# Attention with separate PSUM slots for the two consumers, and the softmax division behind the packing

**Profiler page.** One profiled execution on the slowest core, in us unless ns is written; L12 is line 12 of the kernel. 1 busy time (PEld: TensorE's weight loads), 2 busy tenths in 40 slices (PEclk: granted clock), 3 DMA queues, 4 the chain that ended last, 5 costly groups with the idle time before them and its releaser, 6 DMA issues. The chain is left out here.

```text
span 1858.4 us, 25370 instructions
## 1 busy us (share of the span) xinstructions
PE 1341.5 (72%) x9073; PEld 699.1 (38%) x9073; DVE 1253.6 (67%) x3124; ACT 679.0 (37%) x820; POOL 526.3 (28%) x388
## 2 busy tenths in 40 slices
PE   2676867777677786778876664545447998999996
PEld 2432611112311113325554443323324556655565
DVE  8567388884788856675537466996997875434443
ACT  0243125666156673244423241331332211334431
POOL 6344025001030003332306452763762700000000
PEclk9765769999789997658996766556557999799998
DMA  5422601000500003311043613003003200000000
GB/s 174 117 59 53 138 10 55 7 7 9 114 4 7 7 7 84 83 34 31 1 91 80 137 31 74 1 9 71 1 10 111 80 1 12 1 1 12 12 13 12
DMA packets 57854, 81.71 MB, mean 44 GB/s; under 512 B 18557, under 2 KB 29058, under 8 KB 57474
## 3 DMA queue, kind: packets, MB, share of 16 engines
q1 hardware_dynamic: 43906, 55.09, 11.6%
q10 hardware_dynamic: 10272, 13.47, 4.1%
q0 software_dynamic: 3552, 11.54, 2.1%
HBM read 52.05 MB, written 17.25 MB: 37 GB/s over the span
## 5 line engine op out<-in xcount | busy, mean ns | idle before, releaser
L1041 ACT ACTIVATE area<-psum 128x1024 f32<-128x1024 f32 (+1 forms) x352 | 346.0, 1028 | 371.8 <-PE psum L707 312.9
L1324 DVE TENSOR_REDUCE mhalves<-psum 128x2 f16<-128x1024 f32 x256 | 307.0, 1224 | 37.9 <-PE psum L653 32.2
L734 PE MATMUL psum<-area,vs 128*32 128x512 f32 (+1 forms) x1408 | 232.2, 740 | 9.9 <-ACT area L1041 5.3
L707 PE MATMUL psum<-qs,ks 49*128 49x512 f16 (+1 forms) x640 | 139.4, 447 | 67.2 <-DVE mhalves L1324 25.5
L1660 POOL TENSOR_SCALAR vare<-mv 128x8 f32<-128x8 f32 x16 | 4.0, 248 | 588.5 <-DVE mv L1277 524.9
L653 PE MATMUL psum<-ks,qs 49*128 49x512 f16 x512 | 108.4, 423 | 74.1 <-ACT area L1041 49.6
L518 PE MATMUL psum<-ht,wm 128*128 128x512 f16 x576 | 133.4, 394 | 14.3 <-ACT area L1065 8.4
L695 PE MATMUL psum<-identf,vs 128*77 128x128 f32 x256 | 63.7, 428 | 99.1 <-POOL vs L1724 99.1
L707 PEld LDWEIGHTS psum<-qs,ks 49*128 49x128 f16 (+1 forms) x640 | 32.0, 104 | 260.6 <-issue 117.2
L1696 POOL MEMSET qs<- 1x4096 uint32 x10 | 35.0, 3504 | 329.0 <-PE psum L707 312.2
L1326 DVE TENSOR_REDUCE m<-psum 128x8 f16<-128x616 f32 (+1 forms) x96 | 88.2, 934 | 47.7 <-PE psum L661 46.9
(11 more groups left out here) (207 smaller groups left out, 2428.9 us busy)
## 6 DMA issues: line engine op xcount, KB each, us to landing
scratch<-area SPq DMA_DIRECT2D x28, 512.0 KB, 5.3
ht<-onorm SPq DMA_DIRECT2D x288, 32.0 KB, 2.0
qs<-scratch SPq DMA_DIRECT2D x60, 128.0 KB, 4.1
qs<-scratch ACTq DMA_DIRECT2D x60, 128.0 KB, 4.4
ks<-scratch SPq DMA_DIRECT2D x24, 128.0 KB, 4.0
ks<-scratch ACTq DMA_DIRECT2D x24, 128.0 KB, 6.7
stage<-in_L_xcond_w_m_dram POOLq DMA_DIRECT2D x12, 256.0 KB, 3.4
stage<-in_L_xcond_e_w_dram POOLq DMA_DIRECT2D x12, 256.0 KB, 3.1
```

What stands on the lines that cost most here:

```text
L707: mm = pe.matmul(sl[k][0:nk, j * 512:(j + 1) * 512], ks[lo:lo + HALF, 2 * p + j, at_:at_ + nk], qs[lo:lo + HALF, p, qh * 512:(qh + 1) * 51 ...
L734: mm = pe.matmul(o[32 * c:32 * c + 32, :], vs[0:nk, vt, 2 * p + j, :], e[qh][0:nk, j, :], start=(kt == 0), stop=(kind != "self" or kt == T ...
L1041: act.activation(pr[0:nk, n % RP, :], src[0:nk, :], ACT.Exp, scale=SCALE).then_inc(free(("s", a, b, i)), 1)
L1324: dve.tensor_reduce(mhalves[:, p % 2, n, :, t:t + 1], src, AX.X, ALU.max, negate=True).then_inc(free(("p1", a, b, p, u)), 1)
```

**Starting point.**

- time, median of 3 (lowest to highest): 1858.04 us (1855.57 to 1864.97)
- the profiled execution: time, span: 1860.17 us, 1858.4 us
- granted TensorE clock, mean: 0.802 of full speed
- TensorE matmul busy: 1341.5 us (72%)
- VectorE busy: 1253.6 us (67%)
- ScalarE busy: 679.0 us (37%)
- GpSimd busy: 526.3 us (28%)

**Computes.**

```python
scores = jnp.einsum('bhqd,bhkd->bhqk', q, k) * scale
attn = jax.nn.softmax(scores, axis=-1)
out = jnp.einsum('bhqk,bhkd->bqhd', attn, v).reshape(B, L, H)
x = x + gate * (out @ W_proj + b_proj)
```

**Patch.**

- PSUM: the first pass has two slots of 1024 columns to itself ("first"). The second pass has three of 512 ("half"), and ScalarE exponentiates a step in two halves. One slot of 512 holds the result of a pair, where there were two.
- A pair's result is copied out of PSUM by ScalarE, not normalized. SyncE packs it as before; two more DMAs a pair, issued by ScalarE, collect its sums in a compact tile (8 rows of 512 for each half of the queries and each half of the heads).
- After the projections of the next call, once for each call, VectorE takes the reciprocal of the compact tile (128x512), TensorE spreads the rows over 128 partitions with a matrix of ones and zeros (four matmuls), and VectorE multiplies the packed result by them (two products of 128x1024 from PSUM). The output projection waits for these.

Long lines of the diff are kept, and the forms for the other kinds of attention are cut.

```diff
-        turned = area[:, 7168:8192]
+        sums = area[:, 7680:8192]
+        spread = router_s[:].rearrange("p b n -> p (b n)")[:, 0:P]
...
-        sl = [psum[:, k, :] for k in range(4)] + [psum[:, 2, 512:1024]]
+        sl = [psum[:, k, :] for k in range(4)] + [psum[:, 2, 512:1024], psum[:, 3, 0:512], psum[:, 3, 512:1024], psum[:, 2, 0:512]]
...
-            elif k == "third":
-                k = (0, 1, 3)[turn_of[0]]
-                turn_of[0] = (turn_of[0] + 1) % 3
...
+            elif k == "first":
+                k = turn_of[0]
+                turn_of[0] = 1 - k
+            elif k == "half":
+                k = 4 + half_of[0]
+                half_of[0] = (half_of[0] + 1) % 3
...
-                    k = open_slot(pe, ("s", a, b, i), "third")
...
+                    for j in range(2):
+                        lo = 64 * j
+                        k = open_slot(pe, ("s", a, b, i, j), "half")
...
+                        else:
+                            at_ = kt * P if kind == "self" else b * S
+                            mm = pe.matmul(sl[k][0:nk, :], ks[lo:lo + HALF, 2 * p + j, at_:at_ + nk],
                                            qs[lo:lo + HALF, p, qh * 512:(qh + 1) * 512], start=True, stop=True)
-                    mm.then_inc(sem(f"full{k}"), 1)
+                        mm.then_inc(sem(f"full{k}"), 1)
...
-                        open_slot(pe, ("o", a, b, p), 2 + 2 * (p % 2), signals=False)
+                        open_slot(pe, ("o", a, b, p), 7, signals=False)
...
-                    o = sl[2 + 2 * (p % 2)][:, 0:512]
+                    o = sl[7]
...
-                for g in range(2):
-                    pe.wait_ge(sem(f"pack{g}"), at(f"pack{g}", a, b, HP - 2 + g))
+                pe.wait_ge(sem("spread"), at("spread", 3))
+                pe.wait_ge(sem("inverse"), at("inverse", a, b))
+                for c in range(CC):
+                    k = open_slot(pe, ("inv", a, b, c))
+                    for qh in range(2):
+                        lo = 64 * qh + 32 * c
+                        mm = pe.matmul(sl[k][:, qh * 512:(qh + 1) * 512], spread[lo:lo + 8, :], sums[lo:lo + 8, :], start=True, stop=True)
+                    mm.then_inc(sem(f"full{k}"), 1)
+                for c in range(CC):
+                    emptied(pe, ("inv", a, b, c))
                 for g in range(2):
                     k = open_slot(pe, ("post", a, b, g))
...
+                def out_copy(p):
+
+                    act.wait_ge(sem("pv"), at("pv", a, b, (p + 1) * per - 1))
+                    gn = group_no[(a, b, p)]
...
+                    if gn > 1:
+                        before = next(k for k, v in group_no.items() if v == gn - 2)
+                        act.wait_ge(sem(f"pack{p % 2}"), at(f"pack{p % 2}", *before))
+                        act.wait_ge(sem(f"sums{p % 2}"), at(f"sums{p % 2}", *before))
+                    act.activation(onorm[:, (p % 2) * 512:(p % 2) * 512 + 512], sl[7], ACT.Identity
+                                   ).then_inc(free(("o", a, b, p)), 1)
+
+                def sums_out(p):
+
+                    emptied(act, ("o", a, b, p))
+                    if p == 0 and (a, b) in (("x0", 0), ("w2", 0)):
+                        act.wait_ge(sem("sumset"), at("sumset", a))
...
+                    for qh in range(2):
+                        row, lo = 64 * qh + 32 * (p // 4) + 2 * (p % 4), (p % 2) * 512
+                        act.dma_start(sums[row:row + 2, :], onorm[64 * qh + D:64 * qh + 64:32, lo:lo + 512]
+                                      ).then_inc(sem(f"sums{p % 2}"), mark(f"sums{p % 2}", a, b, p, by=16))
...
+                def copies(i):
+
+                    if per == 2 and i >= 4:
+                        out_copy(i // 2 - 2) if i % 2 == 0 else sums_out(i // 2 - 2)
+                    elif per > 2 and i >= per and i % per in (2, 3):
+                        out_copy(i // per - 1) if i % per == 2 else sums_out(i // per - 1)
+
+                def last_copies():
+
+                    for p in (HP - 2, HP - 1) if per == 2 else (HP - 1,):
+                        out_copy(p)
+                        sums_out(p)
...
-                    src = filled(act, ("s", a, b, i))
+                    for j in range(2):
+                        src = filled(act, ("s", a, b, i, j))
+                        to = pr[0:nk, n % RP, j * 512:(j + 1) * 512]
...
+                        else:
+                            act.activation(to, src[0:nk, 0:512], ACT.Exp, scale=SCALE).then_inc(free(("s", a, b, i, j)), 1)
...
-                        act.activation(pr[0:nk, n % RP, :], src[0:nk, :], ACT.Exp, scale=SCALE).then_inc(free(("s", a, b, i)), 1)
+                    copies(i)
+                last_copies()
...
-                def normalize(p, part):
-
-
-                    gn = group_no[(a, b, p)]
-                    tv = turned[:, (p % 2) * 512:(p % 2) * 512 + 512]
...
-                        dve.transpose(onorm[:, (p % 2) * 512:(p % 2) * 512 + 512], tv).then_inc(sem("on"), mark("on", a, b, p))
-                        return
-                    dve.wait_ge(sem("pv"), at("pv", a, b, (p + 1) * per - 1))
-                    if gn > 1:
...
-                    dve.transpose(tv, sl[2 + 2 * (p % 2)][:, 0:512]).then_inc(free(("o", a, b, p)), 1)
-                    emptied(dve, ("o", a, b, p))
-                    tq = tv.rearrange("p (q d) -> p q d", d=32)
-                    linked(dve.reciprocal(rec[:, 0:16], tq[:, :, D]))
-                    linked(dve.tensor_tensor(tq[:, :, 0:D], tq[:, :, 0:D], rec[:, 0:16].unsqueeze(2).to_broadcast([P, 16, D]), ALU.mult))
...
-                    if per == 2 and i >= 4:
-                        normalize(p - 2, i % 2)
-                    elif per > 2 and p and i % per in (2, 3):
-                        normalize(p - 1, i % per - 2)
-                for q in (HP - 2, HP - 1) if per == 2 else (HP - 1,):
-                    for part in range(2):
-                        normalize(q, part)
...
+            def divide(a, b):
+
+                for g in range(2):
+                    dve.wait_ge(sem(f"sums{g}"), at(f"sums{g}", a, b, HP - 2 + g))
+                dve.reciprocal(sums, sums).then_inc(sem("inverse"), mark("inverse", a, b))
+                cuts = ((0, SHIFT, L - SHIFT), (L - SHIFT, 0, SHIFT)) if ATT[a]["kind"] == "win" else ((0, 0, L),)
+                for g in range(2):
+                    dve.wait_ge(sem(f"pack{g}"), at(f"pack{g}", a, b, HP - 2 + g))
+                for c in range(CC):
+                    src = filled(dve, ("inv", a, b, c))
+                    for lo, to, n in cuts:
+                        mm = dve.tensor_tensor(ht[:, b, c, to:to + n], src[:, lo:lo + n], ht[:, b, c, to:to + n], ALU.mult)
+                    mm.then_inc(free(("inv", a, b, c)), 1)
...
-                    sp.wait_ge(sem("on"), at("on", a, b, p))
+                    emptied(sp, ("o", a, b, p))
+                    if p == 0 and update_left(a, b):
+                        filled(sp, ("post", *update_left(a, b)))
```

More of the change, by code:

```diff
@@ L201, in build @@
     marks = marks or {}
-    seen, count, ring, turn_of = {}, {}, [0], [0]
+    seen, count, ring, turn_of, half_of = {}, {}, [0], [0], [0]
     sched = schedule(stop)
@@ L287, in build @@
         psum = ctx.enter_context(nc.psum_tensor("psum", [P, 4, SLOT], F32))
-        sl = [psum[:, k, :] for k in range(4)] + [psum[:, 2, 512:1024]]
+        sl = [psum[:, k, :] for k in range(4)] + [psum[:, 2, 512:1024], psum[:, 3, 0:512], psum[:, 3, 512:1024], psum[:, 2, 0:512]]
+        parts = {2: (7, 4), 3: (5, 6)}
+        whole_of = {part: k for k, two in parts.items() for part in two}
         n_split = sum(2 * (1 + (ATT[s[1]]["kind"] in ("self", "win"))) if s[0] == "proj" else 2
@@ L322, in open_slot @@
                 ring[0] = (ring[0] + 1) % 4
[L323 to L326, removed]
-            elif k == "third":
-                k = (0, 1, 3)[turn_of[0]]
-                turn_of[0] = (turn_of[0] + 1) % 3
-            elif k == 4 and "whole" in seen:
-                pe.wait_ge(sem("free2"), seen.pop("whole"))
+            elif k == "first":
[4 more added lines that the diff above has]
+                half_of[0] = (half_of[0] + 1) % 3
+            for part in parts.get(k, ()):
+                if seen.pop(("part", part), 0):
+                    pe.wait_ge(sem(f"free{part}"), seen[("opened", part)])
+                seen[("whole", part)] = 1
+            if k in whole_of:
+                seen[("part", k)] = 1
+                if seen.pop(("whole", k), 0):
+                    pe.wait_ge(sem(f"free{whole_of[k]}"), seen[("opened", whole_of[k])])
             n = seen.get(("opened", k), 0)
@@ L391, in stack_in, with update_left @@
                     eng.dma_start(dst, src).then_inc(sem(name), mark(name, a, b, by=16))
+        def update_left(a, b):
+            if b:
+                return (a, b - 1, 1)
+            i = calls.index((a, b))
+            if not i:
+                return None
```

(104 more changed lines are left out.)

1 line of the change is left out of this document (removed).

**Outcome.** Slower: a run takes 5.9% more time than it did.

The kernel became slower: 1972.07 us (median; 1968.7 to 1974.85) against 1858.55 us for the kernel before on the same chip, a ratio of 1.0589 (95% interval 1.0563 to 1.0616). The profiled execution spans 1970.3 us, 111.9 us more than the 1858.4 us of before.

A forecast was written before the change was run, and what follows sets the result against it. It took s1's engines to wait on shared slots, VectorE to bind once it had its own, and VectorE to be nearly full in t2. Sum: -36 - 30 - 22 + 6 + 30 = -52 us, 1806 us; range 1770 to 1848.

The forecast's parts named there:

- 36 + 30 + 22 - 6: Gains forecast in the calls: s1 36 us, t2 30, x0, x1 and w2 22, less 6 lost in s1's last steps.
- The division mostly hidden between the calls: All ten calls: 5 to 9 us each added, mostly hidden where queries and keys are awaited, not before an MLP; 30 us charged.
- Slots of their own take VectorE to its limit: s1 beside the first pass: a pair of steps falls from 2.89 to 2.55 us, VectorE binding; 18 us a call, 36 in all.
- The steps without a first pass: Last steps of an s1 call, where ScalarE alone binds: the split loses some 3 us a call.
- Splitting the exponential: s1: each split costs ScalarE a second fixed part; 512 columns take about 0.58 us, four halves 2.3 us a pair.
- In t2 nearly all of the normalization comes off the path: t2, VectorE busy 24.55 of 25 us: normalization of 18 us a call leaves it, saving 30 us for both calls.
- x0, x1 and w2 gain 20 to 25 us: Six calls: normalization leaves VectorE, but TensorE and the single result slot keep back about half; 20 to 25 us gained.
- the strongest way to slower: Division on the path in all ten calls (+85 us), s1 still at 2.89 us a pair: about 1875 us; slower at all 0.10.

**Why the prediction was wrong.**

I forecast 1806 us, 52 less; it became 1972 us. The main cause of the measured outcome is the place of the division in the engines' programs: it stands behind the projections of the next attention, TensorE waits there for VectorE, and the stretches between the calls grew by 109.8 us (92.3 of them between two attentions) of the 111.9 us that the profiled execution became longer. With the division left out the kernel took 1852.3 us; with the same division put ahead of the projections where an attention follows, 1874.03 us against 1972.07 (the kernel before took 1863.09 beside these two runs).

That is why the kernel became slower. Of the 166 us between forecast and result it makes up about 80, since I had charged 30 for the division; the rest are gains that did not come. By the forecast the calls were to become 82 us shorter (36 + 30 + 22 - 6); they became 2.1 us longer.

- **The division mostly hidden between the calls, 30 us in all. Wrong, and the costliest step: 110 us.** I had priced the parts fairly (5 to 9 us a call of work; the reciprocal was 3.34 us, within the 0.7 to 4 that I allowed). I took for granted that TensorE has a long wait between two calls for queries and keys. It had 0.5 to 4.3 us in six of the eight stretches between two attentions and none for them in the other two, 18.6 us in all. Between the calls of s1 it ran projections and output projection in one go at the full clock, and the next first pass followed within about half a microsecond. And I didn't follow VectorE's program: the reciprocal could have run as soon as its sums were there, but began 31 us after they were sent, behind evictions that wait for TensorE, ScalarE and DMA. The price between the calls of s1 was thus a wait of 9.0 us, 2.1 of spreading, 2.6 until the products were done and 2.0 for a slower output projection.
- **Slots of their own take VectorE to its limit at 2.55 us a pair of steps in s1, 36 us. It held in part, for less, and was given back.** A pair took 2.67 us instead of 2.89 in the steady stretch, and up to the end of its first pass a call gained 6.9 us, not 18. VectorE did not become the limit: it still stood 0.30 us in each pair waiting for TensorE, which stops 0.32 us between two halves of a step, since three halves hold only a step and a half. (The 2.59 us that I took for VectorE's work before were two reductions of 1.23 us and a stop between them.) The steps without a first pass went from 1.83 to 2.45 us a pair, where three slots had held three whole steps: 6.6 us a call, which I had put at 3. The two calls of s1 together took 426.2 us instead of 426.9. Splitting the exponential was cheaper than I thought (four halves in 2.07 us, not 2.3). In the steps without a first pass it cost 0.24 us of the 0.62; the other 0.38 are ScalarE's wait for TensorE.
- **In t2 nearly all of the normalization comes off the path, 30 us. Half: 14 us.** The window I read was full of searches and had no normalization in it. Only four of the eight pairs of a call were normalized beside the search, which became 7.8 us a call shorter; the other four came behind it.
- **x0, x1 and w2 gain 20 to 25 us. Wrong: they lost 16.9 us** (287.3 us instead of 270.4). They gained 14.4 us up to the end of their first passes and lost 31.2 behind it, where with one result slot each product with the values waits for the copy of the one before, and three halves hold less than three whole steps. With two result slots and whole exponentials, the division behind the packing as in the change, these calls took 266.3 us. How the loss divides between the result slot and the halves stays open.
- **What I named as the strongest way to slower came true in its main part**: the division on the path in all ten calls, which I priced at 85 us, and s1 without a gain. I gave 0.10 to any slowdown, and 1875 us to this one; its own terms (-30 - 22 + 6 + 85) come to 1897. The 85 us were an allowance for the work alone. It was 110 because a wait behind other work and a lower clock came on top.

**What to carry to other kernels.**

Work that is moved to a later point is moved in the program of every engine it runs on: before counting it as hidden, find what stands ahead of it in each program, and whether TensorE was really waiting there or only seemed to have a gap. If it was running without a stop, put the short chain ahead of the long evictions: the same instructions, in another place, took 98 us off this kernel (1972.07 to 1874.03). When PSUM is divided anew, count the depth of each ring in steps, and price also the steps in which one consumer runs alone: here they gave back what the others had gained. With a single slot for a result, look where the copy that frees it stands in its engine's program.

**What the runs showed of the hardware.**

- The reciprocal on VectorE grows with the columns: 0.253 us for 128x16 and 3.34 us for 128x512 float32, the latter 4.8 times the 0.69 us of a transpose of that size. The Trainium skill, in "VectorE: DVE Perf Modes", section "First, the fixed hardware budget", describes it as an iterated divide with a repeat count of 8; the runs show the long time, not its reason.
- A wait of TensorE cost more than its length. After a stretch with 0.10 us of work in 9.10 the granted clock was 0.50 (1.2 GHz), and eight spreading matmuls took 2.09 us; with the projections right ahead of them, at a clock of 1.00 (2.4 GHz), the same eight took 1.14 us.
- Halves of an exponential cost ScalarE little more than whole ones: four of 512 columns, one behind the other, took 2.07 us, against 1.94 us for two of 1024.
